# A graph layer and a gated feed-forward on one core: a fifth block of nodes counted instead of gathered

### What is the reference?

```python
def gnn(feat, src, dst, rel, W_rel, b_rel, W_ih, ...):        # feat = layernorm(x)
    S = feat[src]
    edge_nn = lambda x, W, b: relu(relu(x @ W.T + b) @ W.T + b)
    msgs = where(rel == r, edge_nn(S, W_rel[r], b_rel[r]))    # r = 0, 1
    agg = segment_sum(msgs, dst, num_segments=n_nodes)
    i, f, g, o = split(agg @ W_ih.T + b_ih + b_hh, 4)
    hn = sigmoid(o) * tanh(sigmoid(i) * tanh(g))
    return relu(relu(hn @ W1.T + b1) @ W2.T + b2) @ W3.T + b3

x = x + gnn(layernorm(x), ...)
x = x + ffn(layernorm(x))     # the half of the nodes with the highest router weight:
                              # (gelu(n @ w1 + b1) @ w2 + b2) * weight
```

### What does the change do?

`HOT` goes from 4 to 5 and `NK` from 6 to 8, so the first 640 nodes are counted, in eight slot blocks. The first four blocks' sums come out of `aggT` of super-block 0 as before; the fifth block's sum is made by a new step, `fifth`, and put into the ring of sums, whose places are now counted from block `RING0` = 4. In the plan a counted tile is taken as 0.24 us, a twelfth of a dense block as 1.0, a gathered tile as 0.24, and counted tiles are due every 0.36 us in place of 0.5. In VectorE's order the sums of gathered blocks (`close`) and of dense blocks (`dense_sum`) stand up to 8 us later, but before what needs them. The path that doesn't run works on two tiles at a time in place of four, with other semaphores. `dst16` holds the gathered tiles alone.

```diff
-    HOT = 4
+    HOT = 5
-    NK = 6
+    NK = 8
-    GT = 4
+    GT = 2
...
+    RING0 = 4
+    CHOSEN = {}
+    for k in range(NK):
+        lo, hi = nodes_in(k)
+        if lo < RING0 * P:
+            CHOSEN[0, k] = (lo, min(hi, RING0 * P))
+        if hi > RING0 * P:
+            CHOSEN[1, k] = (max(lo, RING0 * P), hi)
...
         def agg(b):
-            return agg_ring[:, (b - HOT) % AB, :]
+            return agg_ring[:, (b - RING0) % AB, :]
-        more_sums = sb("more_sums", [P, NK - 4, D])
+        more_sums = sb("more_sums", [P, 3, D])
         def slot_sums(k):
...
-            return more_sums[:, k - 4, :]
+            return more_sums[:, k - 4, :] if k < 7 else agg_ring[:, 0, :]
...
-            fixed += [[(kind, 0)] for kind in ("aggT", "gates", "W1", "W2", "W3")]
+            fixed += [[(kind, 0)] for kind in ("aggT", "fifth", "gates", "W1", "W2", "W3")]
...
                 if kind == "tile":
-                    return 0.27
+                    return 0.24
                 if kind == "dense":
-                    return 1.15
+                    return 1.0
...
-                now += 0.06 + 0.25 * (hi - lo)
+                now += 0.06 + 0.24 * (hi - lo)
...
-                return LAST_OF[b] == c and b >= HOT + AB and ("aggT", super_of(b - AB)) not in ends
+                return LAST_OF[b] == c and b >= RING0 + AB and ("aggT", super_of(b - AB)) not in ends
...
-                    hot_at = max(hot_at + 0.5, now) if kind == "tile" else hot_at
+                    hot_at = max(hot_at + 0.36, now) if kind == "tile" else hot_at
...
+            def late(end, *needed):
+
+                return max(end, min([end + 8.0] + [starts[place[step]] - 4.0 for step in needed if step]))
...
-                        vector.append((end, 3, ("close", b)))
+                        vector.append((late(end, ("chunk", FIRST_OF[b + 2]) if b + 2 < NB else None,
+                                            ("aggT", super_of(b))), 3, ("close", b)))
...
-                        vector.append((end, 3, ("dense_sum", s[0])))
+                        vector.append((late(end, ("dense", (s[0] + 2, 0)) if s[0] + 2 < NK else ("aggT", 0)), 3,
+                                       ("dense_sum", s[0])))
...
+                elif kind == "fifth":
+                    nc.scalar.activation(agg(HOT - 1), big("fifth", s)[:, 0:D], ACT.Copy).then_inc(big_free, 1)
...
+                elif kind == "fifth":
+                    mine = [k for k in range(NK) if (1, k) in CHOSEN]
+                    b = big("fifth", s)
+                    for k in mine:
+                        last = nc.tensor.matmul(b[:, 0:D], chosen[1, k], slot_sums(k), start=(k == mine[0]), stop=(k == mine[-1]))
+                    last.then_inc(big_full, 1)
...
-                for k in range(NK):
-                    lo, hi = nodes_in(k)
-                    last = nc.vector.tensor_scalar(chosen[k], iota16[:, lo:hi], slot_node[:, k:k + 1], None, ALU.is_equal)
+                for (o, k), (lo, hi) in CHOSEN.items():
+                    last = nc.vector.tensor_scalar(chosen[o, k], iota16[:, lo - 4 * P * o:hi - 4 * P * o], slot_node[:, k:k + 1],
+                                                   float(-4 * P * o), ALU.subtract, ALU.is_equal)
```

More of the change, by code:

```diff
@@ L56, in build @@
     BURST = 4
-    GT = 4
+    GT = 2
     PASSES = -(-TE // GT)
     assert D == 256 and CENTER <= 2048 and NB * P < PAD_DST and 3 * TW <= NB * P and PASSES * GT <= TW
-    assert KEYS <= 512 and HOT * P <= 512 and A * P <= 2 * NB * P
+    assert KEYS <= 512 and  A * P <= 2 * NB * P
     assert sum(SIZES) == NB and max(SIZES) == 4 and min(SIZES[:-2]) == 4
@@ L166, in nodes_in @@
         hi = max([highest_hot(WINS[j][0] + WINS[j][1] - 1) for j in mine] + ([(k + 1) * P] if k < HOT else []))
-        return (0, HOT * P) if k == 0 else (lo, hi)
+        return (0, 4 * P) if k == 0 else (lo, hi)
+    RING0 = 4
[6 more added lines that the diff above has]
+            CHOSEN[1, k] = (max(lo, RING0 * P), hi)
+    assert HOT == RING0 + 1 and RING0 * P <= 512
     CHUNKS = sorted((q, b) for b in range(HOT, NB) for q in range((first_tile(b) - COLD) // 4, (end_tile(b) - 1 - COLD) // 4 + 1))
@@ L246, in build @@
         tmp, keys_i, keys_i2 = dst_f, src_i, rel_i
-        dst16 = sb("dst16", [P, TW], F16)
+        dst16 = sb("dst16", [P, TW - COLD], F16)
         iota_b = sb("iota_b", [P, 2, 4 * P], F16)
@@ L274, in slot_sums @@
                 return fT[:, :, :].rearrange("p c n -> p (c n)")[:, k * D:(k + 1) * D]
-            return more_sums[:, k - 4, :]
-        chosen, used = [], 0
-        for k in range(NK):
-            lo, hi = nodes_in(k)
-            chosen.append(oh_key[:, 2 * used:2 * (used + hi - lo)].bitcast(F32))
-            used += hi - lo
-        assert 2 * used <= KR * 512
+            return more_sums[:, k - 4, :] if k < 7 else agg_ring[:, 0, :]
+        chosen, used = {}, 0
+        for (o, k), (lo, hi) in CHOSEN.items():
+            chosen[o, k] = oh_key[:, used:used + 2 * (hi - lo)].bitcast(F32)
+            used += 2 * (hi - lo)
+        assert used <= KR * 512
         def feat(t):
@@ L390, in build @@
         g_seen = sem("g_seen")
-        g_in = [[sem(f"g_in{h}_{i}") for i in range(GT)] for h in range(2)]
+        g_in = [[sem(f"g_in{h}_{i}") for i in range(GT)] for h in range(4)]
         g_masks = sem("g_masks")
@@ L513, in took @@
                     return 4.0
-                return {"aggT": 0.25, "gates": 1.4, "W1": 0.24, "W2": 0.12, "W3": 0.24, "n2T": 0.25, "F1": 0.24}[kind] * nb
+                return {"fifth": 0.25, "aggT": 0.25, "gates": 1.4, "W1": 0.24, "W2": 0.12, "W3": 0.24, "n2T": 0.25, "F1": 0.24}[kind] * nb
             def ready(kind, s):
@@ L638, in other_orders @@
                     vector.append((end, 3, (kind, s)))
-                if kind in ("aggT", "gates", "W1", "W2", "W3", "n2T", "F1"):
+                if kind in ("aggT", "fifth", "gates", "W1", "W2", "W3", "n2T", "F1"):
                     scalar.append((end, 2, (kind, s)))
@@ L683, in order @@
                         note("big", (kind, s, c))
+                elif kind == "fifth":
+                    note("big", ("fifth", s))
                 elif kind == "gates":
@@ L828, in general @@
                                     g_rows[:, i, :], None, table,
-                                    bass.IndirectOffsetOnAxis(ap=g_index[:, i:i + 1], axis=0)).then_inc(g_in[2 * b // NB][i], 16)
+                                    bass.IndirectOffsetOnAxis(ap=g_index[:, i:i + 1], axis=0)).then_inc(g_in[4 * b // NB][i], 16)
                             pool.reg_add(turn, turn, 1)
@@ L1089, in phase @@
                         for k in range(NK):
-                            lo, hi = nodes_in(k)
-                            last = nc.tensor.matmul(b[:, lo:hi], slot_sums(k)[:, c * P:(c + 1) * P], chosen[k],
-                                                    start=(k == 0), stop=(k == NK - 1), skip_group_check=True)
+                            if (0, k) in CHOSEN:
+                                lo, hi = CHOSEN[0, k]
+                                last = nc.tensor.matmul(b[:, lo:hi], slot_sums(k)[:, c * P:(c + 1) * P], chosen[0, k],
+                                                        start=(k == 0), stop=(k == NK - 1), skip_group_check=True)
                         last.then_inc(big_full, 1)
+                elif kind == "fifth":
+                    mine = [k for k in range(NK) if (1, k) in CHOSEN]
[3 more added lines that the diff above has]
+                    last.then_inc(big_full, 1)
                 elif kind == "aggT":
                     pe.wait_ge(agg_done, start_of(s) + nb - HOT)
+                    if s == super_of(HOT - 1):
+                        read("fifth", 0)
                     turn("aggT", s, lambda j: agg(start_of(s) + j))
@@ L1165, in _ @@
             turn_at = pe.alloc_register("pe_turn")
-            rows_at = [pe.alloc_register(f"pe_rows{h}") for h in range(2)]
+            rows_at = [pe.alloc_register(f"pe_rows{h}") for h in range(4)]
             pe.reg_mov(turn_at, 1)
-            for h in range(2):
+            for h in range(4):
                 pe.reg_mov(rows_at[h], 16)
@@ L1179, in general @@
                             for i in range(GT):
-                                pe.wait_ge(g_in[2 * b // NB][i], pe.snap(rows_at[2 * b // NB], min_val=16, max_val=16 * (PASSES * NB + 1)))
+                                pe.wait_ge(g_in[4 * b // NB][i], pe.snap(rows_at[4 * b // NB], min_val=16, max_val=16 * (PASSES * NB + 1)))
                                 mm = nc.tensor.matmul(bank[:, :], g_hot[:, i, :], g_rows[:, i, :], start=False, stop=False,
@@ L1184, in general @@
                             pe.reg_add(turn_at, turn_at, 1)
-                            pe.reg_add(rows_at[2 * b // NB], rows_at[2 * b // NB], 16)
+                            pe.reg_add(rows_at[4 * b // NB], rows_at[4 * b // NB], 16)
             def count(t):
@@ L1371, in make_keys @@
```

(8 more changed lines are left out.)

### Where does the old version spend its time?

The page is one execution under the profiler, slowest core; times in us unless marked ns, Lnnn a source line. Parts: engine busy times, 40 slices in busy tenths (PEclk is TensorE's granted clock), DMA queues, the critical chain, the costliest instruction groups (busy, mean ns, idle before and its releaser), DMA issues.

```text
span 891.9 us, 8523 instructions
## 1 busy us (share of the span) xinstructions
PE 719.2 (81%) x2724; PEld 403.5 (45%) x2724; DVE 414.6 (46%) x1258; ACT 285.7 (32%) x550; POOL 500.7 (56%) x913
## 2 busy tenths in 40 slices
PE   3989977776787687779679999965996379949987
PEld 1667642233343243345235755522562136516756
DVE  6679689856554545321250423441162105312376
ACT  1443477534343433302124243300421012303521
POOL 4000027767767667567777777677777777776000
PEclk9999989899889898888789999995997679969999
DMA  9111222223333233443233333233333333332004
GB/s 266 48 47 48 95 83 71 80 87 95 91 87 88 84 93 91 160 141 96 84 88 94 95 95 88 78 94 91 92 89 90 93 94 89 92 93 88 7 1 144
DMA packets 42770, 80.93 MB, mean 91 GB/s; under 512 B 9583, under 2 KB 27008, under 8 KB 42720
## 3 DMA queue, kind: packets, MB, share of 16 engines
q0 software_dynamic: 22608, 61.77, 23.9%
q1 hardware_dynamic: 19296, 17.77, 6.2%
q10 hardware_dynamic: 816, 0.79, 0.3%
HBM read 70.54 MB, written 9.75 MB: 90 GB/s over the span
## 4 chain that ended last, share of the span: by engine, by line
POOL 38%; PE 35%; issue 14%; DMA 9%; DVE 3%; ACT 1%; SPq 0%; DVEq 0%; POOLq 0%
POOL ring L850 37%; PE BIG L1078 10%; DMA ring<-message_table,rowT 8%; PE SM L1140 7%; PE BIG L1037 5%; PE AG L1233 4%; PE SM L1048 3%; PE AG L1048 2%; PE BIG L1018 2%; POOL pause_out L842 1%; PE SM L1115 1%; DMA X<-in_x 1%; PE BIG L1065 1%; PE SM L1214 1%; DVE oh_key L1464 0%
## 5 line engine op out<-in xcount | busy, mean ns | idle before, releaser
L850 POOL DMA_INDIRECT ring<-message_table,rowT x471 | 476.6, 1012 | 261.8 <-issue 137.1
L1233 PE MATMUL AG<-ring,onehot 128*128 128x512 f16 x642 | 184.3, 433 | 125.7 <-DMA ring<-message_table,rowT 125.3
L1233 PEld LDWEIGHTS AG<-ring,onehot 128*128 128x128 f16 x642 | 71.6, 120 | 224.5 <-DMA ring<-message_table,rowT 149.1
L1578 DVE TENSOR_TENSOR onehot<-dst,iota_b 128x512 f16<-128x512 f16 (+3 forms) x177 | 86.8, 528 | 91.8 <-PE AG L1233 91.0
L1536 DVE TENSOR_SCALAR oh_key<-iota,lists 128x500 f16<-128x500 f16 (+4 forms) x322 | 95.4, 347 | 62.1 <-PE BIG L1203 61.2
L1203 PE MATMUL BIG<-oh_key,oh_row 128*128 128x500 f16 (+4 forms) x322 | 89.5, 384 | 12.6 <-DVE oh_key L1536 7.0
L1140 PE MATMUL SM<-half_b,late 128*128 128x256 f32 x400 | 93.9, 382 | 0.9 <-ACT late L988 0.6
L1140 PEld LDWEIGHTS SM<-half_b,late 128*128 128x128 f32 x400 | 74.5, 190 | 18.4 <-issue 5.7
L1078 PE MATMUL BIG<-fT,half_a 128*128 128x512 f32 (+1 forms) x192 | 81.1, 577 | 0.0
L1078 PE MATMUL BIG<-half_b,half_a 128*128 128x512 f32 (+2 forms) x200 | 73.0, 521 | 0.5 <-ACT half_b L960 0.5
L988 ACT ACTIVATE late<-BIG,fb 128x512 f32<-128x512 f32 (+2 forms) x56 | 35.6, 641 | 68.8 <-PE BIG L1078 68.8
(11 more groups left out here) (171 smaller groups left out, 746.6 us busy)
## 6 DMA issues: line engine op xcount, KB each, us to landing
ring<-message_table,rowT POOLq DMA_INDIRECT x471, 2.8
message_table<-late SPq DMA_DIRECT2D x10, 512.0 KB, 3.5
out<-X SPq DMA_DIRECT2D x24, 128.0 KB
X<-in_x SPq DMA_DIRECT2D x4, 512.0 KB, 6.3
half_a<-in_f SPq DMA_DIRECT2D x1, 1024.0 KB, 7.4
half_b<-in_f SPq DMA_DIRECT2D x1, 1024.0 KB, 5.6
message_table<-late SPq DMA_DIRECT2D x2, 384.0 KB, 2.9
half_a<-in_w_ih_t SPq DMA_DIRECT2D x1, 768.0 KB, 4.6
```

The source lines that it names most:

```text
L850: nc.gpsimd.indirect_dma_start(ring[:, to * W:(to + 1) * W], None, table, bass.IndirectOffsetOnAxis(ap=rowT[:, t:t + 1], axis=0)).then_inc ...
L1233: mm = nc.tensor.matmul(AG[b % 2][:, :], hot[:, :, i], ring[:, to:to + W], start=(c == FIRST_OF[b] and i == lo), stop=(c == LAST_OF[b] and ...
L1578: nc.vector.tensor_tensor(onehot[:, (c % OR) * 4 * P:(c % OR + 1) * 4 * P].rearrange("p (n t) -> p n t", t=4)[:, :, lo:hi], dst16[:, t + l ...
```

### How fast was the old version?

| | |
|---|---|
| time, median of 3 (us) | 893.53 (886.58 to 895.03) |
| profiled execution: its time, its span (us) | 893.67, 891.9 |
| granted TensorE clock, mean | 0.911 |
| TensorE busy | 719.2 us, 81% |
| VectorE busy | 414.6 us, 46% |
| ScalarE busy | 285.7 us, 32% |
| GpSimd busy | 500.7 us, 56% |

### What happened to the run time?

The kernel now needs 6.2% less time.

The changed kernel takes 835.66 us (median of 10 runs, 833.47 to 840.99), the kernel before 892.29 us (10 runs, 886.31 to 895.03). The ratio is 0.9379, with a 95% interval of 0.9351 to 0.9408: 57 us less. The profiled execution took 836.68 us, its span is 834.9 us (before 891.9), its granted clock 0.957 (before 0.911).

A forecast was written before the change was run, and what follows sets the result against it. The prediction took GpSimd's gathers to bound the kernel: 893.5 - 53 for 37 fewer gathers + 7 for block 12's wait and a nearly full TensorE = 848 us, 832 to 874 in 8 of 10 cases.

The forecast's parts named there:

- the tail after the last gather: End of the kernel, after GpSimd's last gather: 95 us, claimed to stay.
- 7 taken off: Block 12's gathers against super-block 1's read at 480 to 505 us, and TensorE nearly full: 7 us of gain lost.
- What a gather costs: GpSimd's gathers, 126.5 to about 798 us: 1.43 us of path each; 37 fewer save 53 us.
- TensorE's work: TensorE before about 385 us: 14 us less one-hot matmuls, 10 more counts, 27 more dense matmuls; 24 us more.
- The counted part ends 10 to 25 us later: TensorE's counted part: ends some 10 to 25 us later, while block 12 is gathered about 53 us earlier.
- The strongest way to the other side: Plan's durations too low, counted part 60 us later, gathers stall behind block 12, TensorE bounds: 905 us; slower at all 0.06.
- VectorE's later sums: VectorE's order: later sums of blocks take its waits out, a few microseconds at most.

### Why was the prediction right, and where its sum was off?

Forecast were 848 us from 893.5; measured were 835.66 from 892.29. The direction, the mechanism and the range held; the gain was 57 us where 46 were forecast.

**The main cause.** GpSimd issues gathers of 128 rows one after another, and their pace is the path of almost the whole middle stage. The change takes 37 of 471 away. It is shown by putting 37 gathers back into the changed kernel, into a buffer that nothing reads, with TensorE's work and order untouched: 879.16 us, 43.5 us of the 57 lost again. The rest, 13 to 14 us, is read from traces and has no run of its own for each part. Between the kernel before and the one with the gathers put back, both with 471 gathers, 9.1 us lie in the waits in front of the pauses: two pauses fewer, at some 2.1 us of wait each, and the others shorter (1.95 us for 2.13). Another 2.1 us lie in the tail after the last gather. The masks, which the change makes faster by the way, made the kernel before 4 us faster when they were changed alone, and its waits before pauses 4.5 us shorter; so they may be a part of these 9 us, and not a further item.

**Where the sum was off.** Forecast was a gain of 46 us: 53 for the gathers, 7 taken off. The spans differ by 57.0 us: 2.7 us more for the gathers (55.7), the 7 us that were not lost, 3.8 us less tail, and 2.5 us back because the first gather starts later.

**What a gather costs (said: 672 us / 471 = 1.43 us, 53 us in all).** Mis-sized by a little. The 672 us end at 798 us, where the chain of waits leaves GpSimd for the last time:

```profile
795.89 2.69 DMA ring<-message_table,rowT
798.63 2.32 PE AG L1233 x5
```

But only 453 of the 471 gathers are in these 672 us, and 672 / 453 is 1.48. TensorE became the path while 18 gathers were still to come: they start from 798.4 to 823.9 us. From the first gather to the last it is 697.4 us before and 641.7 us after, 1.48 us each in both, so 37 are 55 us. The stage shrank by 55.7 us. The tail after the last gather, said to be 95 us and to stay, is 68.0 us before and 64.2 after. In the changed kernel the chain stays with the gathers to the very last one. With the 37 gathers put back it does too, and the tail is 65.9 us; so TensorE's being last cost the kernel before only some 2 to 4 us (estimate, 68.0 less 65.9 or 64.2).

**TensorE's work (said: 24 us more).** Too high. The one-hot matmuls of gathered tiles went from 184.3 to 156.0 us, the counts from 89.5 to 100.4, the dense matmuls from 80.8 to 101.0: together 2.8 us more. The forecast took the old price of a matmul. The counts came as forecast; most of the difference is in the 594 one-hot matmuls that stay, at 0.263 us of busy time each for 0.287 (14 us), the rest in the dense ones, at 0.25 for 0.27. The granted clock between 250 and 300 us had been 0.93, in a stage where TensorE stopped for landings (rows that had not arrived) for 51.5 us until 390 us; with those waits at 19.1 us it was 1.00. With the plan's changes alone and four blocks counted it was 29.8 us of waits and 0.97. That the stops held the clock down fits these three, but no run shows it apart.

**The counted part ends 10 to 25 us later (said, with 7 us taken off).** This step failed. It ended 10 us earlier, its last matmul at 385.8 us for 395.3, in spite of 137 more matmuls. The waits for landings held more room than the added work needed, and the denser plan put the work there. (The plan is the fixed order of TensorE's work; the program builds it from assumed durations of the steps and from how often a counted tile is due, and the change lowered these four numbers.) With the plan's old numbers the same work ended at 447 us. The date matters because the sum of block 12 takes the place of block 4's in the ring of eight sums, which comes free when super-block 1 (blocks 4 to 7) is read. It was read at 460.4 us (477.0 before; 480 to 505 forecast), and GpSimd's waits for TensorE stayed at 3.3 us in all.

**The strongest way to the other side (said: the plan's shorter durations are too low, gathers stall behind block 12, 905 us).** It did not come, and its trigger was the wrong way round: the stall is real, but it is the old, longer durations that bring it. With five blocks counted but the plan's four old numbers and the sums at once in VectorE's order, the counted part ended at 447 us, 51 us later than before the change, super-block 1 was read at 510.2 us, the one-hot matmuls stood still from 478 to 511 us, GpSimd stopped for 10 us, for TensorE in all for 35.3 us, and the kernel took 857.5 us and not 905. Ten places for sums in place of eight took that stop away and gave 841.5 us with the same late counted part. With the plan's new numbers but the sums at once it took 839.0 us, the same as the changed kernel within the noise. So the new numbers together are worth 22 us here. With four blocks counted, the same numbers and later sums bring nothing (ratio 0.9989, 0.9970 to 1.0008), though the counted part ended 60 us earlier.

**VectorE's later sums (said: a few microseconds at most).** This held as far as the runs can tell: VectorE waits 45 us less in front of its sums, off the path, and with them or without them the kernel takes the same time within a noise of some 4 us.

### What carries over to other kernels?

Where one engine goes at a steady pace from the first to the last instruction of a stage, price its work by the starts of the first and the last one, or divide the time until the chain of waits leaves it by what was issued until then: the chain goes to another engine as soon as that one ends last, while the first still works. Work moved from the bounding engine to one that only waits was nearly free here, as it fitted into the waits, but the order decided: look for the buffer whose release it postpones, and work out by when it is needed, before and after. The same reordering was worth nothing while the other engine had room (0 us with four blocks) and 22 us with five: test it on the kernel that needs it.

### What did the runs show of the hardware?

Masks of 128x512 in half precision took 549 ns when the quad's four targets start at an odd element of their buffer (311 + 4q), and 422 ns when they start at a multiple of four, with the order of the work unchanged. The Trainium skill, "VectorE: DVE Perf Modes", section "Mode 2×_1P — pack two bf16 into one 32-bit read", asks for 16-bit operands with step one that start at a multiple of 4 bytes. By that rule the trace agrees in which of the two is faster. It gives two results a cycle for that mode; the trace shows a gain of 1.3 only. No run here tells why, nor that the two masks differ in this mode.

Gathers on GpSimd took 2.4 to 2.5 us in place of 0.95 us while VectorE ran key masks of 400 and 500 columns and row masks without a gap, at the start of the counted part. Timeline of the changed kernel (start us, us, engine, line):

```profile
137.37 2.38 POOL L866 DMA_INDIRECT ring<-message_table,rowT  x1 [0.30 <-issue]
137.75 1.84 DVE L1563 TENSOR_SCALAR oh_key<-iota,lists 128x400 f16<-128x400 f16 x7
...
139.50 0.77 DVE L1571 TENSOR_SCALAR oh_row<-iota,lists 128x128 f16<-128x128 f16 x4
...
140.05 2.46 POOL L866 DMA_INDIRECT ring<-message_table,rowT  x1 [0.30 <-issue]
140.19 2.16 DVE L1563 TENSOR_SCALAR oh_key<-iota,lists 128x500 f16<-128x500 f16 x8
```

The Trainium skill, "SBUF — State Buffer", section "Who interferes with whom", says that GpSimd is shut out of a port pair that it shares with VectorE while VectorE runs such an operation with one source in its two-port modes. The trace agrees in direction, but not for each gather: the one at 130.40 us took 0.97 us, though VectorE ran key masks of 128x250 beside it without a gap. No run here took VectorE's masks away, so the cause is not shown. It is no part of the 57 us: the gathers' busy time above 0.95 us each (the median) comes to about 30 us in both kernels.
